# A fused cross-attention and FFN kernel: its first group of batches and their scan placed ahead of the other start work

**Profiler page.** How to read it: one execution, slowest core, us unless ns; L and a number is a source line. 1 busy time by engine, 2 the same in 40 slices (tenths; PEclk the granted TensorE clock), 3 DMA queues, 4 the chain that set the end, 5 groups by cost and what they waited for, 6 DMA issues and landing times.

```text
span 279.5 us, 10159 instructions; the slowest of 8 cores (273.3 to 279.5 us)
## 1 busy us (share of the span) xinstructions
PE 214.3 (77%) x3963; PEld 141.7 (51%) x3978; DVE 225.4 (81%) x554; ACT 164.8 (59%) x394; POOL 181.1 (65%) x164
## 2 busy tenths in 40 slices
PE   0069660086598789999979899987999999987385
PEld 0055420042476566667656666755666766654131
DVE  1988613999928789999898989879898999999943
ACT  1068830244077678968887795866656647645150
POOL 8360040299094698687688769759879797779700
PEclk9999997559689999999999999999999999999959
DMA  5998894696216747988858669657466536323013
GB/s 130 296 338 212 254 329 127 168 311 192 72 46 182 206 116 225 287 232 247 261 202 257 188 206 245 202 187 196 141 193 215 175 118 198 108 94 123 2 75 150
DMA packets 19179, 52.48 MB, mean 188 GB/s; under 512 B 3832, under 2 KB 6008, under 8 KB 19128
## 3 DMA queue, kind: packets, MB, share of 16 engines
q1 hardware_dynamic: 19128, 51.79, 60.5%
HBM read 41.72 MB, written 10.06 MB: 185 GB/s over the span
## 4 chain that ended last, share of the span: by engine, by line
PE 45%; DVE 27%; issue 14%; ACT 8%; DMA 4%; POOL 1%; DVEq 1%; SPq 0%; ACTq 0%; POOLq 0%
PE work L685 10%; PE y L734 7%; PE qk L651 5%; DVE bn L1160 4%; PE turn L572 3%; ACT zq L983 2%; PE work L664 2%; PE y L732 2%; DMA x_sb<-in_x 2%; PE work L698 2%; PE y L712 2%; PE turn L585 2%; DVE dec L1194 2%; PE arg L631 2%; DVE o_sb L1295 2%
## 5 line engine op out<-in xcount | busy, mean ns | idle before, releaser
L398 POOL TENSOR_TENSOR x<-x,w_out 128x512 f32<-128x512 f32 x30 | 43.0, 1434 | 2.1
L393 POOL TENSOR_TENSOR x<-x,h_r 128x512 f32<-128x512 f32 x30 | 32.4, 1080 | 18.3 <-DVE x L1245 14.5
L685 PEld LDWEIGHTS work<-c_first,dec 128*64 128x64 f32 x512 | 32.4, 137 | 11.8 <-issue 11.7
L685 PE MATMUL work<-c_first,dec 128*64 128x65 f32 x512 | 36.5, 224 | 2.3 <-DVE carry L1201 1.4
L651 PE MATMUL qk<-qT,kT 64*64 64x128 f32 (+1 forms) x1024 | 29.4, 253 | 10.2 <-DVE dec L1194 10.2
L685 PE MATMUL work<-c_sb,dec 128*64 128x65 f32 x512 | 36.8, 224 | 0.5 <-issue 0.5
L403 POOL TENSOR_TENSOR x<-x,o_sb 128x512 f32<-128x512 f32 x29 | 36.8, 1288 | 0.0
L651 PEld LDWEIGHTS qk<-qT,kT 64*64 64x64 f32 x1024 | 25.1, 136 | 16.3 <-issue 13.3
L837 ACT ACTIVATE dec<-arg 128x384 f32<-128x384 f32 x64 | 30.5, 477 | 4.8 <-PE arg L634 4.8
L685 PEld LDWEIGHTS work<-c_sb,dec 128*64 128x64 f32 x512 | 32.4, 138 | 0.6 <-issue 0.6
L1160 DVE BATCH_NORM_STATS2 bn<-x_sb 128x6 f32<-128x512 f32 x32 | 21.4, 685 | 11.9 <-issue 10.5
(11 more groups left out here) (169 smaller groups left out, 555.4 us busy)
## 6 DMA issues: line engine op xcount, KB each, us to landing
c_sb<-in_ctx SPq DMA_DIRECT2D x16, 520.0 KB, 7.3
x_sb<-in_x SPq DMA_DIRECT2D x16, 512.0 KB, 6.8
kT<-in_keys SPq DMA_DIRECT2D x16, 512.0 KB, 7.8
o_sb<-in_x SPq DMA_DIRECT2D x16, 512.0 KB, 5.4
out<-o_sb SPq DMA_DIRECT2D x15, 512.0 KB, 3.5
c_first<-in_ctx SPq DMA_DIRECT2D x32, 130.0 KB, 5.4
arg_queries<-query_parts SPq DMA_DIRECT2D x16, 144.0 KB
query_parts<-arg_queries SPq DMA_DIRECT2D x2, 576.0 KB
```

The lines of the kernel that those rows point to most:

```text
L393: eng.tensor_tensor(h, h, h_r[:, t * NH:(t + 1) * NH].unsqueeze(2).broadcast_to([P, NH, DH]), ALU.mult).then_inc(h_normed[t].sem, 1)
L398: eng.tensor_tensor(h, h, w_out[:, :], ALU.mult).then_inc(h_scaled[t].sem, 1)
L685: last = mm(work_ps[rows, u, c * W:(c + 1) * W], heads_dec[:, slot * Q:(slot + 1) * Q], src, start=True, stop=True)
```

**Timings so far.**

| what | before |
|---|---|
| median of 3 runs (lowest to highest) | 282.66 us (281.55 to 284.79) |
| profiled execution, its own time | 281.26 us |
| span of its slowest core | 279.5 us |
| spans of the 8 cores | 273.3 to 279.5 us |
| busy: PE, DVE, POOL, ACT | 214.3, 225.4, 181.1, 164.8 us |
| granted TensorE clock in 0:36, 36:47, 47:63, 63:80 us | 1.00, 0.90, 0.54, 0.80 |
| busy share of the DMA engines in 0:36, 36:47, 47:63, 63:80 us | 0.86, 0.77, 0.70, 0.39 |
| VectorE busy in 0:36, 36:47, 47:63, 63:80 us | 24.79, 0.52, 14.89, 13.46 us |
| chain that ended last, by engine | PE 45%, DVE 27%, issue 14%, ACT 8%, DMA 4% |

**Reference program.**

```python
q = layernorm(x)                                   # over 512
ig, fg = gates(concat([q, ctx, ctx]))              # 8 input and 8 forget gates a row
cs = cumsum(log_sigmoid(fg), axis=rows)
log_D = tril(cs[s] - cs[t] + ig[t]);  top = max(log_D, over t)
C = (q @ ctx.T / 8) * exp(log_D - top)             # by head
n = maximum(abs(C.sum(-1)), exp(-top)) + 1e-6
h = (C / n) @ ctx
x = x + headnorm(h) * out_w
z = bfloat16(layernorm(x))
y = (e4m3(z / s_in) @ e4m3(w_ffn / s_k)) * (s_in * s_k)
x = x + (bfloat16(y) + bias)
```

**Patch.**

- SyncE loads in another order: x and keys of the first four batches, then the FFN's weights, then what the first scores need; the blank image of the query parts is written per group; out_w and the bias come last.
- The prelude of ScalarE, VectorE and TensorE first takes four batches through LayerNorm and gates, then the first scan, and batches 4 and 5 between and behind the scan's steps. The identity's bfloat16 copy and the scales' constants are made later.
- GpSimd copies the unit rows into `arg_queries` (VectorE did), and clears `c_first` last. The scan's two subtractions of the first group go from GpSimd to VectorE.
- The flag is negated: the narrow copy of the slots is the body of `If`, the wide one that of `Else`.
- All four chunks of the FFN's weights are split by VectorE and rounded by GpSimd, two of them ahead of the slots, with scratch in `x1` and `g_sb`; VectorE's own rounding of the last chunk (`whole_weights`) is gone, the split of the last chunk is in slot 0 and the bias rows are in slot 1.
- In VectorE's slots the LayerNorm statistics and moments of a coming batch are made one slot later (m + 9 becomes m + 8, m + 10 becomes m + 9); ScalarE's slots, with the logarithm of those moments (`x_logs`), are as they were.
- TensorE's two stretches of filler matmuls in slot -3 are gone, others stand in the prelude.

```diff
...
@@ -290,10 +293,10 @@
                 slot(Batch(index), *mode)
         def slots_by_range(eng, slot):
-            with eng.If(eng.value_load(wide[0:1, 0:1].bitcast(i32)) > 0):
+            with eng.If(eng.value_load(narrow[0:1, 0:1].bitcast(i32)) > 0):
+                slots(slot, False)
+            with eng.Else():
                 slots(slot, True)
-            with eng.Else():
-                slots(slot, False)
         def live(b):
             return b.exists(B)
@@ -376,14 +379,18 @@
         def weight_scratch(c):
-            return (x1[:, (c + 1) % 2, i, :] for i in range(2))
-
-
-        N_FFN_W_SET, N_WHOLE_SET = ROUNDING * (C - 1), SPLITTING + ROUNDING
-        N_POOL_SET, N_FIRST_SET, N_SCAN_SET = 2, 11, 12
+            if c % 2 == 0:
+                return (x1[:, 1, i, :] for i in range(2))
+            tiles = g_sb[:, 1, :, :, :].rearrange("p t c w -> p t (c w)")
+            return (tiles[:, i, 0:F] for i in range(2))
+
+
+        N_FFN_W_SET = ROUNDING * C
+        N_POOL_SET = 2
+        N_NORM_SET, N_GATE_SET, N_SCAN_SET, N_IDENT_SET = 3, 6, 7, 8
         N_BIAS = 7
         N_WIDE = (SPLITTING + ROUNDING) * WIDE_PIECES
-        N_PARTS, N_BLANK, N_PART_SET = 16 * 4, 16 * 2, 3 + PART_RING
+        N_PARTS, N_PART_SET = 16 * 4, 3
         def head_norm(queue, eng, b, t):
...
@@ -492,37 +512,42 @@
             begin_x(Batch(0))
             sp.dma_start(ident[:, :], c_ident).then_inc(gate_w_in, 16)
             sp.dma_start(w_gates[:, :, :, :], gate_w).then_inc(gate_w_in, 16)
-            for col, s in ((0, s_in), (1, s_k)):
-                sp.dma_start(sc[:, col:col + 1], s.partition_broadcast(P)).then_inc(scales_in, 16)
+            sp.dma_start(own_rows[Q:ROWS, :], c_own).then_inc(own_rows_in, 16)
             begin_x(Batch(1))
+            begin_x(Batch(2))
             begin_keys(Batch(0))
-            begin_x(Batch(2))
+            begin_x(Batch(3))
             begin_keys(Batch(1))
             sp.dma_start(b_if[:, :], gate_b).then_inc(scan_consts_in, 16)
             sp.dma_start(gsel[:, :, :], c_gsel).then_inc(scan_consts_in, 16)
-            sp.dma_start(own_rows[Q:ROWS, :], c_own).then_inc(scan_consts_in, 16)
-            begin_x(Batch(3))
             begin_keys(Batch(2))
             begin_keys(Batch(3))
+            for col, scale in ((0, s_in), (1, s_k)):
+                sp.dma_start(sc[:, col:col + 1], scale.partition_broadcast(P)).then_inc(scales_in, 16)
+            sp.dma_start(w_ffn[:, :, :], ffn_w.rearrange("(c p) f -> p c f", p=P)).then_inc(ffn_w_in, 16)
             begin_x(Batch(4))
+            blank(0)
             begin_x(Batch(5))
+            load_c(ZERO)
+            begin_x(Batch(6))
+            store_parts(ZERO)
             begin_keys(Batch(4))
-            sp.dma_start(w_ffn[:, :, :], ffn_w.rearrange("(c p) f -> p c f", p=P)).then_inc(weights_in, 16)
-            sp.dma_start(b_ffn[:, :], bias.partition_broadcast(P)).then_inc(weights_in, 16)
-            sp.dma_start(w_out[:, :], out_w.partition_broadcast(P)).then_inc(weights_in, 16)
-            begin_keys(Batch(5))
-            for index in range(EARLY, EARLY + 3):
-                begin_x(Batch(index))
-            load_c(ZERO)
-            blank()
             sp.wait_ge(first_zeroed, 1)
             load_first(ZERO)
-            begin_x(Batch(EARLY + 3))
-            store_parts(ZERO)
-            for index in range(PART_RING):
-                load_parts(Batch(index))
-            for index in range(EARLY, RING):
-                begin_keys(Batch(index))
+            load_parts(ZERO)
+            begin_keys(Batch(5))
+            begin_x(Batch(7))
+            blank(1)
+            begin_keys(Batch(6))
+            load_parts(Batch(1))
+            load_c(Batch(1))
+            sp.dma_start(w_out[:, :], out_w.partition_broadcast(P)).then_inc(weights_in, 16)
+            begin_x(Batch(8))
+            begin_keys(Batch(7))
+            load_first(Batch(1))
+            load_c(Batch(2))
+            sp.dma_start(b_ffn[:, :], bias.partition_broadcast(P)).then_inc(weights_in, 16)
+            begin_x(Batch(9))
             def slot(m):
                 if live(m + 10):
...
@@ -736,8 +761,6 @@
                 last.then_inc(y_summed[t].sem, 1)
             def slot(m, wide_z):
-                if m.k == -3:
-                    keep_clock(4096, y_ps)
                 if live(m + 3):
                     arg(m + 3, 0)
                 if ahead(m + 9):
@@ -796,26 +819,32 @@
                     states(m + 3)
-            for index in range(EARLY):
+            for index in range(GROUP):
                 for i in range(2):
                     turn_round(Batch(index), i)
-                if index >= 1:
-                    gates(Batch(index - 1))
-                if index == GROUP:
-                    scan_rows(ZERO)
-            gates(Batch(EARLY - 1))
-            pe.wait_ge(*gates_kept.of(Batch(EARLY - 2)))
+                if index >= 2:
+                    gates(Batch(index - 2))
+            gates(Batch(GROUP - 2))
+            gates(Batch(GROUP - 1))
+            scan_rows(ZERO)
+            pe.wait_ge(dve_set, N_IDENT_SET)
             keep_clock(3072, turn_ps)
+            for i in range(2):
+                turn_round(Batch(GROUP), i)
+            keep_clock(2048, turn_ps)
             scan_turn(ZERO)
-            keep_clock(4096, turn_ps)
+            for i in range(2):
+                turn_round(Batch(GROUP + 1), i)
+            keep_clock(2048, turn_ps)
+            gates(Batch(GROUP))
+            gates(Batch(GROUP + 1))
             slots_by_range(pe, slot)
         @block.scalar
         def _(act):
             af = nc.scalar.activation
             nc.scalar.preload_act_table_set("natural_log_exp_and_others")
-            act.wait_ge(dve_set, N_FIRST_SET)
-            act.wait_ge(pool_set, N_POOL_SET)
+            act.wait_ge(dve_set, N_NORM_SET)
             def keep_turned(b, i):
                 act.wait_ge(*turned[i].of(b))
...
@@ -1044,29 +1075,41 @@
                     parts_high(m + 4)
-            for index in range(EARLY + 2):
-                if index < EARLY:
+            for index in range(GROUP + 1):
+                if index < GROUP:
                     x_logs(Batch(index))
                     x_rstds(Batch(index))
-                if 1 <= index <= EARLY:
+                if index >= 1:
                     norm_apply(Batch(index - 1), 0)
-                if index == GROUP + 2:
-                    keep_gates(Batch(index - 3))
-                for i in range(2):
-                    if index >= 2:
+                if index >= 2:
+                    for i in range(2):
                         keep_turned(Batch(index - 2), i)
-                if index >= 3 and index != GROUP + 2:
-                    keep_gates(Batch(index - 3))
-                if index == GROUP + 2:
-                    scan_abs(ZERO)
-                    scan_exp(ZERO)
-                    scan_relu(ZERO)
-                    scan_log(ZERO)
+                if index == GROUP:
+                    keep_gates(Batch(0))
+            for i in range(2):
+                keep_turned(Batch(GROUP - 1), i)
+            for index in range(1, GROUP):
+                keep_gates(Batch(index))
+            scan_abs(ZERO)
+            scan_exp(ZERO)
+            scan_relu(ZERO)
+            scan_log(ZERO)
+            x_logs(Batch(GROUP))
+            x_rstds(Batch(GROUP))
             parts_high(ZERO)
+            norm_apply(Batch(GROUP), 0)
             parts_middle(ZERO)
             scan_exps(ZERO)
-            keep_gates(Batch(EARLY - 1))
+            for i in range(2):
+                keep_turned(Batch(GROUP), i)
+            x_logs(Batch(GROUP + 1))
+            x_rstds(Batch(GROUP + 1))
             keep_facs(ZERO)
+            norm_apply(Batch(GROUP + 1), 0)
+            for i in range(2):
+                keep_turned(Batch(GROUP + 1), i)
+            keep_gates(Batch(GROUP))
+            keep_gates(Batch(GROUP + 1))
             slots(slot)
         @block.vector
...
@@ -1113,11 +1159,10 @@
                     ins.then_inc(weights_split, 1)
                     dve.wait_ge(weights_split, c * SPLITTING + steps[0])
-                if c == 1:
-
-                    dve.wait_ge(*turned[1].of(Batch(EARLY - 1)))
-                if c == 2:
-                    dve.wait_ge(ffn_w_set, ROUNDING)
+                if c == 0:
+                    dve.wait_ge(ffn_w_in, 16)
+                if c >= 2:
+                    dve.wait_ge(ffn_w_set, ROUNDING * (c - 1))
                 val, mag = weight_scratch(c)
                 split_e4m3fn(ve, w_ffn[:, c, :], s_inv[:, 1:2], val, mag, step)
...
@@ -1205,6 +1238,8 @@
                 dve.wait_ge(*summed[1].of(b))
                 if b.follows(2):
                     dve.wait_ge(*h_centred[1].of(b - 2))
+                elif b.k == 1:
+                    dve.wait_ge(ffn_w_set, N_FFN_W_SET)
```

(162 more changed lines are left out.)

28 lines of the change are left out of this document (6 added, 22 removed).

**Estimate beforehand.** The prediction took a serial start, not any engine's total, to bound the kernel: 282.7 us, less 23 us at the start, plus 14 us for the later statistic, gave 273.7 us; it predicted 273 us, range 263 to 283 us.

**After the run.** New time over old: 1.1115, so slower.

| | before | after |
|---|---|---|
| median | 283.51 us (281.55 to 284.79, 4 runs) | 314.66 us (314.07 to 316.3, 4 runs) |
| ratio of the runs, 95% interval | | 1.1115 (1.1029 to 1.1201) |
| spans of the 8 cores | 273.3 to 279.5 us | 308.4 to 312.4 us |

The change makes the kernel 31 us slower. Medians are of all executions; ratios and intervals leave out those in which the cores of one die ran slower at a lower clock, or which were over 1.5% above the fastest of their kernel. The page of the changed kernel has these lines: engines with their busy time, the 40 slices, and the chain that ended last.

What follows compares the result with a forecast made beforehand.

Steps and rivals of the forecast that it cites:

- The statistic costs time in five slots: LayerNorm statistic made in its logarithm's slot: VectorE stands some 3.5 us more in five slots, less 0.7 us slack each, 14 us lost.
- The start gains 23 us: Serial start up to VectorE's first attention product: from 72.10 us to near 49 us, 23 us gained.
- The scan 7 us sooner: First group's scan matmul on TensorE, at 29.93 us before: near 23 us, 7 us sooner.
- 8 us at the branch: VectorE's branch, 10.03 us of issue jumping past the untaken body: the used body falls through, 8 us gained.
- what the start gains reaches the end: After the first product sixteen batches follow at the old pace, so the start's 23 us reaches the end.
- 8 us where VectorE's own rounding stood: VectorE's rounding of the last weight chunk, up to 69.29 + 1.63 us, goes to GpSimd: 8 us gained.
- The rival, 284 us: Branch's 10 us is code fetch under saturated queues: start gains only 13 us, statistic takes it back; no separate chance given.
- The 261 us put down for a hidden wait: Case in the slots: if the statistic's wait is hidden, the kernel takes 261 us; no separate chance given.

**Why the prediction was wrong.**

The prediction was 273 us, 263 to 283 us, and faster; the kernel took 314.66 us against 283.51 us. **The main cause is the LayerNorm statistic, which VectorE makes a slot later while ScalarE's logarithm of it kept its place in the middle of ScalarE's slot.** Made late in the old kernel, with nothing else changed, it cost 25.5 us (309.74 against 284.27 us). Put back in the changed kernel it gave back 16.7 us (297.98 against 314.66 us). Left late, but with the logarithm moved to the end of ScalarE's slot, the kernel took 296.21 us, which gives back 18.5 us. The mechanism is a double wait: in a slot ScalarE idles 4.27 us at the logarithm until VectorE's moments are there, then works 3.5 us, and VectorE idles 3.76 us for the reciprocal root (`r`) behind that work. Five slots between 100 and 190 us hold 19.0 us of that one VectorE wait; before there were 1.7 us in the whole run. The second cause is SyncE's new order of loads, which stood behind two waits and brought x late: mending it gave back 8.0 us.

The forecast was 41 us too low. The start, forecast to gain 23 us, gained nothing (25 us of the miss), and the statistic cost 25.5 us instead of 14 us (11.5 us of it). Either alone would have used up the 9 us that the kernel was to gain. In what follows a product is one of VectorE's 32 multiplications of scores by decays, two a batch, and its time is the mean of the eight cores.

Point by point:

- **The statistic costs time in five slots: right in mechanism and number of slots, mis-sized.** The prediction took 3.5 us less 0.7 us of slack, five times: 14 us. In the old kernel with the late statistic alone VectorE's idle time at that wait was near that, 18.9 us in five. But the five steps of two products from the 5th to the 15th took 22.4 us more than before (181.64 - 153.43 less 99.55 - 93.74), 4.5 us each: the slack saved nothing, and each slot lost 0.7 us beyond the idle time. Why is not shown; TensorE's granted clock from 100 to 190 us was 0.85 there on the slowest core and 1.00 before, which may be a part. The slots before the fifth product, for which the prediction had put down nothing, cost 5.8 us more: on the slowest core ScalarE waited 11.3 us for moments between 60 and 105 us (1.3 us before), and VectorE once 3.1 us for a decay that ScalarE makes.
- **The start gains 23 us: wrong, it gained nothing.** The first product came at 72.1 us against 70.2 us. This is the step that failed by most. It had three terms.
- *The scan 7 us sooner:* it was at 30.77 us, against 29.93 us before. x came early, and VectorE's first statistics started 4.4 us sooner (6.02 against 10.46 us), but its first normalisation ended 3 us later (17.73 against 14.73 us). Two instructions on the gates' weights took 1.92 and 2.67 us while GpSimd copied the unit rows (0.20 and 0.21 us before), and the first normalisation 3.27 us beside GpSimd's fill (0.55 us before): 6.9 us more between the two points, which is more than the 4.4 us. The kernel before had one such long instruction ahead of its first statistics, the identity's cast (2.67 us; 0.23 us where the change put it). By the coincidence in time it is GpSimd's work that makes them long; no run took it back alone.
- *8 us at the branch:* the gap did vanish (10.48 us of idle time at the branch became 0.21 us, and 0.34 us with the branch turned alone). But with the branch turned alone the first product moved 5.7 us and the end 0.8 us, and the time was 0.997 (0.992 to 1.0021) of before. A new stop of TensorE, 2.2 to 3.9 us on every core in the middle of one sum, took about half, by its place and length. The step that failed is "what the start gains reaches the end".
- *8 us where VectorE's own rounding stood:* the rounding went, and a new wait took its place. SyncE's queue stood 19.2 us at the scan's parts and 7.2 us at a blank image; DMA was busy for 0.13 of the stretch from 36 to 47 us (0.77 before), and the x of the next batches came late. With the loads taken out from behind these waits the kernel took 306.7 instead of 314.66 us, and with the statistic put back as well some 288.5 instead of 297.98 us. The prediction had no term for what each issue in the new order waits for.
- **The rival, 284 us,** was a start gain of only 13 us, because the branch would cost VectorE its 10 us either way while loads fill the queues. It did not: with the branch turned alone the idle time was 0.34 us, with DMA busy for 0.77 of the time from 36 to 47 us on the slowest core of both kernels. No rival had a start that gains nothing, or a statistic that costs nearly double. The 261 us put down for a hidden wait should be 259.7 us by the same sum (282.7 - 23).

With the statistic put back and the loads mended, the kernel is still 1.0182 (1.003 to 1.0334) of before. What makes up those last 5 us (0.018 of 283 us) stays open. The rows of this kernel show two candidates. VectorE still waits 3.1 to 13.9 us for x, by core, most of it between the 1st and the 2nd product. And the bias rows, moved from an empty stretch into slot 1, hold up the 4th product by 3.7 us. Neither was taken back alone.

**What to carry to other kernels.**

When a producer is moved later, look up its consumer's place in the consumer's own in-order list, and what in that list the producer's engine needs next: two in-order engines that wait for each other in turn, here 4.27 us at one and 3.76 us at the other in a slot, cost the kernel 4.5 us a slot, with no engine given more to do. Moving the consumer to just ahead of its own consumer took the wait away. In a list of DMA issues a wait holds up every load behind it; put the loads that wait for nothing ahead of the store that waits for a long chain, and compare the DMA share of each stretch before and after. A gain at the start counts only as far as later points of the run keep it: with the branch turned alone, of 5.7 us at the first product, 0.8 us was left at the last.

**What the runs showed of the hardware.**

- A jump over the untaken body left VectorE idle for 10.48 us, 10.03 us of it one piece of issue; with the needed body laid right behind the branch it was 0.34 us, with all else equal. The Trainium skill, "Runtime: NRT & Kernel Launch", section "Instruction fetch mechanics", says that prefetch is purely sequential and that a taken branch to a target outside the current window must fetch it before going on. By that rule, the trace agrees: 10.48 us against 0.34 us.
- VectorE's one-source instructions got longer beside GpSimd's: the 128x64 copy 2.67 us against 0.21 us, the 128x512 normalisation 3.27 us against 0.55 us. Two 128x512 statistics beside the same fill took 1.29 us, as without it. In this listing of both engines the copy and the normalisation end as GpSimd's instruction does or just after:

```profile
6.74 5.44 POOL L1505 CAST arg_queries<-own_rows 48x3072 bf16<-48x3072 f32 x2 [4.82 <-DMA own_rows<-in_c_own]
...
9.57 2.67 DVE L1135 COPY w_c<-w_gates 128x64 f32<-128x64 f32 x1
...
12.24 5.21 POOL L1507 MEMSET arg_queries<- 64x6144 bf16 x1
...
14.46 3.27 DVE L1220 TENSOR_SCALAR q_nat<-x_sb,r,nb 128x512 f32<-128x512 f32 x1
```

  The copy ends at 12.24 us, when GpSimd's copies are over (6.74 + 5.44 = 12.18 us), and the normalisation at 17.73 us, after its fill (17.45 us). In the kernel before, VectorE's cast of the identity took 2.67 us and ended at 8.91 us, GpSimd's fill at 8.83 us. The Trainium skill, "SBUF — State Buffer", section "SBUF: two separate sides", has the port pair that the two engines share as an exclusive lock for a whole instruction. By that rule, the trace agrees: the ends coincide within 0.3 us.
- With the branch turned alone, TensorE stood 2.20 to 3.85 us on all eight cores between two matmuls of one sum, with no wait in the code and none in the profile but "issue"; before, it had no such stop between 60 and 120 us. Nothing here shows why.
- TensorE's granted clock was 0.87 in the stretch from 80 to 120 us of the changed kernel, where it was busy for 28.14 us, and 1.00 before, where it was busy for 36.00 us. So it stood for a part of the time at the lower of its two levels (1.2 and 2.4 GHz) while it waited more. What that added to the loss was not measured.
